# The third graph layer in seven passes, with a TensorE loop of two blocks and rings of two places

## The diff under test

The third layer goes through all 52 chunks once for each of the seven block numbers. A pass has one PSUM bank for its sums (4 or 5 in turn), which VectorE copies to SBUF when the pass is over. TensorE's program becomes a loop over two blocks in each pass. Gathers go to two banks in turn. The messages have two places (three before), the node windows two, one loaded for each block instead of for each chunk, and the edge weights are loaded all at once. The clearing of `agg3` moves behind the layer.

```diff
+RING = 2
+class PassBlock(Block):
+    def __init__(self, b, chunk, count):
+        self.b, self.chunk, self.count = b, chunk, count
+        self.number = count * b + chunk
+        self.h0 = BG * b
...
+            def load_window(blk):
+                if blk.number >= RING:
+                    wait_alone(sp, gathered[2], blk.number - RING + 3)
+                base = window_base(sp, blk.chunk + 1)
+                sp.dma_start(x_win[:, blk.number % RING, :, :], x2p_dram[bass.ds(base, WIN), :].rearrange(
+                    "(a p) f -> p a f", p=P)).then_inc(win_in[blk.number % RING], 16)
...
+                sp.dma_start(w_all[:, :, :], w_dram.rearrange("c p h -> p c h")).then_inc(weights_in, 16)
...
             def sum_targets():
                 v.memset(msg3[:, :, :, D], 1.0)
+                dve.sem_inc(taken[2], RING - 1)
+                dve.wait_ge(weights_in, 16)
                 def take(blk):
                     dve.wait_ge(gathered[2], blk.number + 3)
-                    dve.wait_ge(chunk_in[0][blk.par], 32 * blk.turn + 32)
-                    if blk.number >= 3:
-                        dve.wait_ge(summed[2], blk.number)
-                    v.tensor_tensor(msg3[:, blk.third, :, 0:D], banks[:, 7, 0:BG * D].rearrange(
+                    if blk.number >= RING:
+                        dve.wait_ge(summed[2], blk.number - RING + 3)
+                    v.tensor_tensor(msg3[:, blk.number % RING, :, 0:D], banks[:, blk.number % RING, 0:BG * D].rearrange(
...
+                def make_hot_s(blk):
+                    if blk.number >= RING:
+                        dve.wait_ge(summed[2], blk.number - RING + 3)
...
+                def keep_pass(b):
+                    dve.wait_ge(summed[2], NCH * (b + 1) + 2)
+                    v.tensor_copy(target_sums[:, BG * b:BG * (b + 1), :], banks[:, 4 + b % 2, 0:BG * REC].rearrange(
+                        "p (g f) -> p g f", f=REC)).then_inc(pass_kept, 1)
...
-                for blk, more in straight():
+                for blk, more in by_pass():
                     if more >= 1:
-                        take(blk.ahead(1))
+                        take(nth(blk.number + 1))
                     if more >= 3:
-                        make_hot_td(2, blk.ahead(3))
+                        make_hot_td(nth(blk.number + 3))
                     if more >= 1:
-                        subtract_first(blk.ahead(1))
+                        subtract_first(nth(blk.number + 1))
                     make_hot_s(blk)
+                    if blk.b and blk.chunk == 3:
+                        keep_pass(blk.b - 1)
...
-                for blk, more in straight():
-                    if more >= 2:
-                        pe.wait_ge(taken[2], blk.number + 2)
-                        gather(blk.ahead(2))
-                    scatter(blk)
+                turns = NCH // RING
+                def one_turn(b, i, last):
+                    for r in range(RING):
+                        n = NCH * b + RING * i + r
+                        if not last or r < RING - 2:
+                            past, ahead = divmod(r + 2, RING)
+                            pe.wait_ge(taken[2], n + 2)
+                            gather(n + 2, turns * b + i + past, ahead)
+                        scatter(n, r, 4 + b % 2)
+                gather(0, 0, 0)
+                gather(1, 1 // RING, 1)
+                for b in range(BPC):
+                    start_pass(b)
+                    with pe.Fori(0, turns - b // (BPC - 1)) as i:
+                        one_turn(b, i, False)
+                one_turn(BPC - 1, turns - 1, True)
```

More of the change, by code:

```diff
@@ L196, in build_program @@
         near3 = sb("near3", [P, HB * P // 2], BF16, late)
-        far_now = sb("far_now", [P, 2, BG * P], BF16, late)
         dl_bc = sb("dl_bc", [P, HB * P], BF16, late)
         agg3 = sb("agg3", [P, NT], F32, late)
+        w_all = sb("w_all", [P, NCH, HB], F32, late)
         parts3 = sb("parts3", [P, HB, 3, YA], BF16, late)
-        hot_td = sb("hot_td", [P, 2, 2, BG * P], BF16, late)
+        spare = agg3[:, :].bitcast(BF16)
+        hot_td = spare[:, 0:8 * BG * P].rearrange("p (r k m) -> p r k m", r=4, k=2)
+        far_now = spare[:, 8 * BG * P:10 * BG * P].rearrange("p (r m) -> p r m", r=2)
+        target_sums = agg3[:, 5 * BG * P:5 * BG * P + HB * REC].rearrange("p (h f) -> p h f", f=REC)
         hot_d3 = sb("hot_d3", [P, 2, BG // 2, WIN, 2], BF16, late)
-        hot_s = hot_d3[:, :, :, 0:P, :]
-        msg3 = sb("msg3", [P, 3, BG, 3 * D + 1], F32, late)
+        hot_s = [hot_d3[:, r % 2, :, r // 2 * P:r // 2 * P + P, :] for r in range(4)]
+        msg3 = sb("msg3", [P, 4, BG, 3 * D + 1], F32, late)
         top3 = msg3[:, :, :, :].rearrange("p s g q -> p (s g q)").bitcast(BF16).rearrange(
-            "p (s g q t) -> p s g q t", s=3, g=BG, t=2)[:, :, :, :, 1]
+            "p (s g q t) -> p s g q t", s=4, g=BG, t=2)[:, :, :, :, 1]
         logit = sb("logit", [P, 2, BG], F32, late)
         gate = sb("gate", [P, 2, BG], F32, late)
-        x_win = sb("x_win", [P, 2, 2, 3 * D], BF16, late)
+        x_win = sb("x_win", [P, RING, 2, 3 * D], BF16, late)
         b_win = sb("b_win", [P, 2, 2, 4], BF16, late)
-        w_chunk = sb("w_chunk", [P, 2, HB], F32, late)
         deg = sb("deg", [P, HB], F32, late)
@@ L262, in build_program @@
         near8, hot_far = near3[:, :].bitcast(F8), dl_bc[:, :].bitcast(F8).rearrange("p (b k m) -> p b k m", b=BPC, k=2)
+        room_of = lambda blk: slice(blk.number % BPC * BG * P, (blk.number % BPC + 1) * BG * P)
         halves = lambda blk: slice(blk.across.start // 2, blk.across.stop // 2)
@@ L281, in build_program @@
                                                          sem("x_in"), sem("cleared"))
-        lows_made, lows_turned, base_made, base_spread, digits_made = (
-            sem("lows_made"), sem("lows_turned"), sem("base_made"), sem("base_spread"), sem("digits_made"))
+        lows_made, lows_turned, base_made, base_spread = (
+            sem("lows_made"), sem("lows_turned"), sem("base_made"), sem("base_spread"))
         hot_h_made, grouped, group_copied, prefixed, prefix_copied = (
@@ L313, in build_program @@
         nodes_zeroed, sums_cleared = sem("nodes_zeroed"), sem("sums_cleared")
+        win_in = chunk_in[0] + [sem(f"win_in{r}") for r in range(2, RING)]
+        weights_in, pass_kept = sem("weights_in"), hot_t_made[3]
         turned = {q: sem(f"turned{q}") for q in (0, 1, 3)}
@@ L386, in straight, with by_pass, nth @@
                 yield Block(n // 14, n % 14), BLOCKS - 1 - n
+        def by_pass():
+            for n in range(BLOCKS):
+                yield nth(n), BLOCKS - 1 - n
+        def nth(n):
+            return PassBlock(n // NCH, n % NCH, NCH)
         def window_base(eng, entry):
@@ L520, in load_dl @@
             def load_dl(blk):
-                sp.dma_start(dl_bc[:, blk.across],
-                             row_dram[bass.ds(blk.chunk, 1), 1, blk.h0:blk.h0 + BG, :]
+                sp.dma_start(dl_bc[:, room_of(blk)],
+                             row_dram[blk.chunk:blk.chunk + 1, 1, blk.h0:blk.h0 + BG, :]
                              .rearrange("c h r -> c (h r)").to_broadcast([P, BG * P])
-                             ).then_inc(dl_in[blk.b], 16)
+                             ).then_inc(dl_in[blk.number % BPC], 16)
             def load_near(blk):
@@ L535, in store_far, with load_chunk @@
             def store_far(blk):
[L536 to L540, removed]
-                base = window_base(sp, chunk + 1)
[L542 to L550, removed]
+                sp.wait_ge(far_kept, 2 * blk.number + 6)
+                sp.dma_start(far_dram[blk.chunk, blk.b, :, :], far_now[:, blk.number % 2, :]
+                             ).then_inc(far_out[blk.number % 2], 16)
+            def load_window(blk):
[4 more added lines that the diff above has]
+                    "(a p) f -> p a f", p=P)).then_inc(win_in[blk.number % RING], 16)
+            def load_chunk(chunk, par):
+                base = window_base(sp, chunk + 1)
+                with nc.allow_non_contiguous_dma(reason="rows of four"):
+                    sp.dma_start(b_win[:, par, :, :], bp_dram[bass.ds(base, WIN), :].rearrange(
+                        "(a p) f -> p a f", p=P)).then_inc(chunk_in[1][par], 16)
             def fast():
                 load_params(1)
+                for slot in (0, 1):
+                    sp.wait_ge(w_out[slot], 16 * (TURNS + 1))
+                sp.wait_ge(turned[1], 1)
+                sp.dma_start(w_all[:, :, :], w_dram.rearrange("c p h -> p c h")).then_inc(weights_in, 16)
                 sp.wait_ge(ready[1], 1)
@@ L558, in fast @@
                 first = Block(0, 0)
-                load_chunk(0, 0, 0)
+                for k in range(RING):
+                    load_window(nth(k))
                 for k in range(BPC):
[L561 to L565, removed]
+                    load_dl(nth(k))
+                for blk, more in by_pass():
```

(122 more changed lines are left out.)

## The program it belongs to

```python
def _L2_gnn_ref(x, rows, cols, vals, weight):          # rows = src, cols = dst, vals = edge_weight
    gathered = x[cols] * vals[:, None]
    z = jax.ops.segment_sum(gathered, rows, num_segments=x.shape[0])
    return z @ weight
x = _layernorm(x + _L2_gnn_ref(x, src, dst, edge_weight, L2_gnn_weight), axis=-1)
```

## Baseline

| what | value |
|---|---|
| time, median of three runs | 11290.93 us |
| time of the profiled execution | 11313.92 us |
| its span | 11312.2 us |
| TensorE busy, matmul | 6016.2 us (53%) |
| VectorE busy | 6652.1 us (59%) |
| ScalarE busy | 3307.4 us (29%) |
| GpSimd busy | 4178.3 us (37%) |
| granted TensorE clock, 9000 to 9200 us | 0.78 |
| DMA share, 9000 to 9200 us | 0.63 |

### Its profile

How to read it: one execution, slowest core, us unless ns; L and a number is a source line. 1 busy time by engine, 2 the same in 40 slices (tenths; PEclk the granted TensorE clock), 3 DMA queues, 4 the chain that set the end, 5 groups by cost and what they waited for, 6 DMA issues and landing times.

```text
span 11312.2 us, 282749 instructions
## 1 busy us (share of the span) xinstructions
PE 6016.2 (53%) x120824; PEld 5528.3 (49%) x120824; DVE 6652.1 (59%) x7354; ACT 3307.4 (29%) x4321; POOL 4178.3 (37%) x4075
## 2 busy tenths in 40 slices
PE   3411121212212121228888577777677777689998
PEld 3311121211112121217777566666577777689998
DVE  4311131222213131239998899999677777789997
ACT  1100010100001010104444455555466666500000
POOL 5676656565666656560000000000033333322221
PEclk6555555655556565559999788888777777799998
DMA  9951111111111111114443466666366666456663
GB/s 145 172 78 22 23 21 23 20 23 22 23 22 21 23 21 23 20 40 149 150 150 116 162 196 197 198 198 195 118 203 201 201 207 203 160 189 197 199 197 125
DMA packets 1123504, 1317.04 MB, mean 116 GB/s; under 512 B 581347, under 2 KB 869283, under 8 KB 1122213
## 3 DMA queue, kind: packets, MB, share of 16 engines
q1 hardware_dynamic: 767105, 737.91, 24.2%
q10 hardware_dynamic: 252322, 510.54, 14.2%
q0 software_dynamic: 103168, 54.68, 2.3%
HBM read 902.26 MB, written 400.43 MB: 115 GB/s over the span
## 4 chain that ended last, share of the span: by engine, by line
issue 24%; another core or an unknown queue 23%; PE 18%; DVE 17%; ACT 7%; DMA 5%; DVEq 4%; ACTq 3%; SPq 0%; POOL 0%; POOLq 0%
PE banks L1593 7%; DVE hot_d L950 5%; ACT near_now L1339 5%; DMA source_marks<-near_now 4%; PE banks L1604 4%; DVE hot_t L961 3%; PE banks L1449 2%; DVE msg L1097 2%; DVE msg L1103 2%; DVEq L976 2%; PE banks L1474 1%; PE banks L1442 1%; DVEq L829 1%; PE banks L1443 1%
## 5 line engine op out<-in xcount | busy, mean ns | idle before, releaser
L672 POOL DMA_INDIRECT slot_table<-recs,idx_now x3224 | 3157.7, 979 | 1071.6 <-issue 971.9
L1539 PE MATMUL banks<-hot_d,msg 128*96 128x256 bf16 x15288 | 2152.7, 293 | 650.1 <-DVE msg L1032 421.9
L1539 PEld LDWEIGHTS banks<-hot_d,msg 128*96 128x96 bf16 x15288 | 1790.7, 130 | 802.0 <-DVE msg L1032 459.6
L799 DVE COPY banks<-lo 128x31 f32 (+1 forms) x52 | 9.9, 191 | 3475.0 <-ACT before L1231 3357.7
L1442 PE MATMUL banks<-hot_h,below 128*128 128x98 bf16 x3224 | 429.0, 238 | 2819.2 <-issue 2324.4
L1442 PEld LDWEIGHTS banks<-hot_h,below 128*128 128x128 bf16 x3224 | 342.1, 113 | 2921.6 <-issue 2494.3
L683 POOL TENSOR_TENSOR msg<-msg 128x448 f32<-128x448 f32 x728 | 964.5, 1325 | 2102.8 <-DVE msg L1051 1063.3
L950 DVE TENSOR_TENSOR hot_d<-lodl,banks 128x2560 bf16<-128x2560 bf16 (+1 forms) x884 | 1489.4, 1685 | 13.5 <-remote 13.3
L1370 ACT CAST far_now<-hot_td 128x3584 fp8e4<-128x3584 bf16 x364 | 1154.3, 3179 | 562.7 <-DVE hot_td L969 336.9
L688 POOL MEMSET agg<- 128x12800 f32 x1 | 10.8, 10765 | 3085.4 <-DMA x_parts<-parts 3085.4
L1593 PE MATMUL banks<-x_win,hot_td 128*128 128x32 bf16 x30576 | 879.5, 182 | 286.4 <-issue 265.8
(11 more groups left out here) (184 smaller groups left out, 9607.8 us busy)
## 6 DMA issues: line engine op xcount, KB each, us to landing
lo_bc<-row_table ACTq DMA_DIRECT2D x364, 448.0 KB
dl_bc<-row_table SPq DMA_DIRECT2D x364, 448.0 KB, 5.0
target_marks<-far_now SPq DMA_DIRECT2D x364, 448.0 KB, 3.6
dl_bc<-target_marks SPq DMA_DIRECT2D x364, 448.0 KB, 4.2
lo_bc<-row_table ACTq DMA_DIRECT2D x468, 320.0 KB
slot_table<-zeros SPq DMA_DIRECT2D x52, 1617.0 KB, 11.8
rec_in<-slot_table ACTq DMA_DIRECT2D x364, 231.0 KB, 2.8
source_marks<-near_now ACTq DMA_DIRECT2D x364, 224.0 KB, 2.2
```

The lines of the kernel that those rows point to most:

```text
L672: pool.indirect_dma_start(out=slot_dram[c.number], out_offset=bass.IndirectOffsetOnAxis(ap=idx_now[:, c.slot, g:g + 1], axis=0), in_=recs[ ...
L1539: mm = t.matmul(banks[0:3 * D, 6 + blk.par, 0:WIN], rows[:, g, :], hot[:, blk.slot, g // 2, :, g % 2], start=(blk.b == 0 and g == 0), stop ...
```

## A guess before measuring

Each third-layer block was taken to cost VectorE's whole round, then a scatter, with restart and handovers: about 4.95 us. 364 blocks times 0.4 us (+146 us) and perhaps 5 us for passes gave 11,440 us, range 11,340 to 11,560.

## On the chip

Slower: a run takes 0.68% more time than it did.

The changed kernel takes 11377.41 us, median of ten runs (11360.33 to 11412.74), against 11304.78 us of the kernel before (ten runs): a ratio of 1.0068, interval 1.0052 to 1.0084. It is slower by about 73 us, under one per cent but clear of the noise. The profiled execution took 11383.98 us, its span is 11382.2 us.

A forecast was written before the change was run, and what follows sets the result against it.

The forecast's parts named there:

- The cause forecast: Third layer: with two message places, VectorE's work and the scatter no longer overlap; a block takes about 4.95 us.
- +146 us for the blocks: Third layer: 364 blocks, each 0.4 us longer, add 146 us.
- 5 for the passes: Third layer: seven starts of a pass add perhaps 5 us.
- TensorE waits for its own instructions before the change, 1.17 us a block: Third layer before the change: TensorE's 397 us standstill over 1,550 us read as waiting for instructions, about 1.17 us a block.
- Without the rings, the loop would take a block to about 3.4 us: Third layer: a TensorE loop of two blocks removes most instruction waiting, by itself bringing a block to about 3.4 us.
- VectorE's round of 3.36 us, then a scatter of 1.21 to 1.33: Third layer, each block: from start of take to end of hot_s 3.36 us, followed by a scatter of 1.21 to 1.33.
- Handovers and a restart of the idle TensorE, 0.3 us together: Third layer, each block: two handovers and a restart of the idle TensorE, estimated at 0.3 us together.
- 4.55 us a block before: Third layer before the change: 44 blocks pass in 200 us, 4.55 us each.
- The passes, the weights' load and the clearing of sums add next to nothing: Seven pass starts add perhaps 5 us; the weights' load and later clearing of the sums lie beside other work.

## Review

### Why the prediction was right in direction and high in size

The kernel became slower by 73 us (ratio 1.0068, interval 1.0052 to 1.0084); forecast were 11,440 us, +146 us for the blocks and 5 for the passes, with a range of 11,340 to 11,560 that held the time. The cause forecast is the cause found; its size was about twice too large.

The main cause is a wait. With two places for the messages, VectorE may write the messages of block n+1 only when TensorE's scatter has read those of n-1, and that scatter needs marks which are VectorE's last instruction in the round before. So VectorE's round and the scatter stand one behind the other in every block, where three places let them overlap. In the changed kernel TensorE stood still 383 us for these marks, and VectorE 465 us for the scatter, in 1,550 us. Shown twice: with those marks made one step earlier, and nothing else touched, the third layer fell from 1752 to 1264 us and the kernel to 10,963 us, 0.965 of the kernel before (11,372 us on the chip of that run); with only the wait of two places put into the kernel before, its layer rose from 1687 to 1810 us and its time by 0.9%.

- *TensorE waits for its own instructions before the change, 1.17 us a block.* Right; 1.19 us by the layer's own 4.64 us a block. In the changed kernel these waits are nearly gone, and the packets that bring instructions fell from 330 between 8250 and 9800 us to 12. With the marks one step earlier, a loop against the same program written out gave 3.47 against 4.85 us a block.
- *Without the rings, the loop would take a block to about 3.4 us.* Borne out, though the loop was not put into the kernel before by itself: in the changed kernel with the marks one step earlier a block took 3.47 us, with VectorE then busy 98% of the time.
- *VectorE's round of 3.36 us, then a scatter of 1.21 to 1.33.* Right: 3.36 us, then 1.23 or 1.35.
- *Handovers and a restart of the idle TensorE, 0.3 us together.* Too large; no row of the kernel before gave this term. The scatter starts 0.05 us after the marks, and the next round 0.10 us after the scatter: 0.15 us. A block takes 4.81 us where 4.95 were forecast; 364 times 0.14 us are 51 us of the error.
- *4.55 us a block before.* Too small. It was read from one stretch of 200 us; over the whole layer of the kernel before it is 1687.3 / 364 = 4.635 us. 364 times 0.085 us are another 31 us. The difference for each block was thus 0.18 us and not 0.4.
- *The passes, the weights' load and the clearing of sums add next to nothing.* Right: from the third layer's last scatter to the end are 1462 us, and were 1464; the layer began 7 us later. The copy of a pass's sums, 0.64 us of VectorE, lies in VectorE's wait for the scatter: the block in which it stands at 8444.30 us takes 4.75 us, like those beside it.

Two limits of nearly the same height lie side by side here: instructions delivered to TensorE, 4.64 us a block in the kernel before, and the circle of VectorE and scatter, 4.81 us. The change took the first away and put the second in its place. Removing only one of them changes little. With two places, the late marks and TensorE's program written out, the layer took 1780 us; the loop alone made it 1752, the earlier marks alone 1764, and both together 1264.

What stays open: with the marks earlier and the program written out, TensorE waited 1.33 us a block for instructions, more than the 1.19 us of the kernel before. The written-out one also loads a window for each block and has the rings of two places; which of them lengthens the wait wasn't tried.

### What to carry to other kernels

When a ring is made shorter, write down the order of each engine's program and go around: which instruction frees the place, what does it need, and is that the instruction just ahead of the one that waits? If so, two engines take turns, and moving one instruction ahead can be worth as much as more places: here 3.47 us a block against 3.53 with four places. Read the time of a block before the change from the whole stage and not from one short stretch, since a difference of two per cent in it was more than a third of the forecast's error here. And when a large stall disappears with little gain, look for the wait that took its place.

### What the runs showed of the hardware

A written-out TensorE program of 252 weight loads and matmuls a block draws one packet of 16 KB for each block (5.41 MB in 330 packets, in the kernel before), and with 3.45 us of TensorE's work for a packet (1256.9 us busy over 364 blocks) the next one isn't there in time: 1.19 us of standstill a block, up to 4.4 us at once. The Trainium skill, page "Runtime: NRT & Kernel Launch", section "Instruction fetch mechanics", has the refill in blocks of 16 KiB, which the packets bear out, calls its cost mostly hidden, and says that kernels prefer full unrolling where possible; here the refill cost 1.19 us a block, and with the marks one step earlier the kernel took 10,963 us with the loop and 11,463 us written out, so the measurement decides. A loop is kept: with 504 instructions of that kind in it 12 packets came in 1,150 us, with 1,008 it was 29 in 1,200 us. The same section gives TensorE's store as 128 KiB or 2,048 instructions and speaks a few lines on of two 16 KiB lines in all; the loop of four blocks fits the first and not the second.

The granted clock, in stretches of 200 us of the third layer, was 0.74 to 0.79 before the change, 0.68 or 0.69 after it, where TensorE stands still about 1.2 us before a scatter (383 us, 323 times), and 0.98 to 1.00 with the marks one step earlier, where TensorE is busy 94% of the time; its levels are 1.2 and 2.4 GHz. The values between are averages: short stretches of the changed kernel lie at 0.50 or 1.00 (stretch, length; busy us and instructions of PE, PEld, DVE, ACT, POOL; clock, DMA share, GB/s):

```profile
9003.35:9005.70 2.35, 2.35 (x84) 2.29 (x84) 2.30 (x5) 0.67 (x2) 0.00 (x0) 0.50 0.85 247
9006.85:9008.10 1.25, 1.25 (x46) 1.25 (x47) 0.00 (x0) 1.25 (x1) 0.69 (x1) 0.50 0.52 168
9011.70:9012.85 1.15, 1.15 (x42) 1.10 (x42) 0.00 (x0) 1.15 (x1) 0.71 (x1) 1.00 0.73 236
```

Matmuls of 32 columns hardly felt the level. The 42 of a scatter took 1.35 us in the second of these stretches, at 1.2 GHz, and 1.23 us in the third, at 2.4 GHz; the 84 of a gather took 2.42 us in the first, at 1.2 GHz, and 2.25 us with the marks one step earlier, where the clock was at 1.00 (9000.50 to 9002.70 us).
